# Recurrence of a fused four-layer kernel: h to TensorE in fp32, plus one unread matmul per step

**Profiler page.** One profiled execution on the slowest core, in us unless ns is written; L12 is line 12 of the kernel. 1 busy time (PEld: TensorE's weight loads), 2 busy tenths in 40 slices (PEclk: granted clock), 3 DMA queues, 4 the chain that ended last, 5 costly groups with the idle time before them and its releaser, 6 DMA issues. The chain is left out here.

```text
span 1379.0 us, 33449 instructions
## 1 busy us (share of the span) xinstructions
PE 1140.9 (83%) x9946; PEld 901.5 (65%) x9946; DVE 948.2 (69%) x3723; ACT 559.4 (41%) x1899; POOL 354.1 (26%) x379
## 2 busy tenths in 40 slices
PE   5589999999999999999999988657777777777775
PEld 2368778778778778778778767535555555555554
DVE  2476897897797797797797786346666666666665
ACT  0243444444455354454444444223333333333333
POOL 1133433433333333343343342100000000000000
PEclk9999999999999999999999999855555555555555
DMA  8100011011011001001101000000000000000000
GB/s 269 60 31 1 1 40 39 0 38 38 4 34 38 9 29 38 19 19 38 38 0 38 23 1 24 24 20 21 18 17 19 19 19 17 17 19 19 19 18 14
DMA packets 52500, 39.60 MB, mean 29 GB/s; under 512 B 5095, under 2 KB 49259, under 8 KB 52460
## 3 DMA queue, kind: packets, MB, share of 16 engines
q1 hardware_dynamic: 46564, 30.95, 7.4%
q10 hardware_dynamic: 5896, 8.15, 1.9%
HBM read 30.70 MB, written 8.39 MB: 28 GB/s over the span
## 5 line engine op out<-in xcount | busy, mean ns | idle before, releaser
L1691 PEld LDWEIGHTS bank<-h_parts,v_rec 128*128 128x128 bf16 x3840 | 142.3, 106 | 206.0 <-DVE h_parts L1569 203.3
L1691 PE MATMUL bank<-h_parts,v_rec 128*128 128x32 f16 x3840 | 171.3, 190 | 126.4 <-DVE h_parts L1569 126.2
L1670 PE MATMUL bank<-rowsT,u_rec 128*128 128x128 f32 x384 | 149.0, 493 | 0.4 <-ACT rowsT L1608 0.4
L1279 PEld LDWEIGHTS bank<-statesT,w_in 128*128 128x128 f32 x1152 | 132.4, 192 | 15.9 <-DVE skip L763 13.9
L1641 POOL TENSOR_TENSOR rstd<-var,root 128x1 f32<-128x1 f32 x64 | 34.7, 542 | 416.4 <-DVE var L1536 416.4
L1279 PE MATMUL bank<-statesT,w_in 128*128 128x128 f32 x1152 | 140.4, 278 | 1.2 <-DVE skip L763 1.2
L1614 ACT ACTIVATE factor<-bank 128x32 f32<-128x32 f32 x256 | 51.5, 201 | 215.2 <-PE bank L1691 215.2
L1563 DVE TENSOR_TENSOR_SCAN cell<-factor,addend 128x64 f32<-128x64 f32 x256 | 74.6, 291 | 89.3 <-ACT addend L1616 75.3
L1113 POOL TENSOR_TENSOR shares<-expo,ssum 128x512 f32<-128x512 f32 x64 | 71.8, 1133 | 152.0 <-DVE ssum L662 152.0
L1569 DVE TENSOR_TENSOR h_parts<-o_gate,tanh_c 128x32 f16<-128x32 f32 x256 | 49.3, 192 | 76.1 <-ACT tanh_c L1620 76.1
L1670 PEld LDWEIGHTS bank<-rowsT,u_rec 128*128 128x128 f32 x384 | 96.4, 312 | 0.7 <-ACT rowsT L1608 0.7
(11 more groups left out here) (225 smaller groups left out, 2569.4 us busy)
## 6 DMA issues: line engine op xcount, KB each, us to landing
adj_a<-in_adj SPq DMA_DIRECT2D x16, 512.0 KB, 3.8
adj_t<-in_adj SPq DMA_DIRECT2D x16, 512.0 KB, 4.5
x_scratch<-X SPq DMA_DIRECT2D x32, 128.0 KB, 1.9
x_in<-x_scratch SPq DMA_DIRECT2D x64, 64.0 KB, 1.8
out<-x_out SPq DMA_DIRECT2D x64, 64.0 KB
w_in<-in_in_wT ACTq DMA_DIRECT2D x1, 2336.0 KB, 14.1
w_out<-in_hy_out_wT ACTq DMA_DIRECT2D x1, 1024.0 KB, 11.4
consts<-in_consts SPq DMA_DIRECT2D x1, 352.0 KB
```

Source lines behind the costliest of these rows:

```text
L1279: last = T.matmul(psum[:, (j % KT) * 128:(j % KT + 1) * 128], w["in"][:, k, j * 128:(j + 1) * 128], statesT[:, k, :], start=(k == 0), stop ...
L1670: last = T.matmul(gates[q % 2][g][:, 0:C], w["u"][:, g * F:(g + 1) * F], rowsT[:, q % 2, :], start=True, stop=False, skip_group_check=True)
L1691: last = T.matmul(gates[q % 2][g][:, k * B:(k + 1) * B], w["v"][:, share, g * F:(g + 1) * F], h_parts[:, part, :], start=False, stop=True, ...
```

**Starting point.**

| what | value |
| --- | --- |
| device time, median of 3 | 1381.49 us (1376.75 to 1382.42) |
| span of the profiled execution | 1379.0 us |
| busy over the span: PE, PEld, DVE, ACT | 1140.9, 901.5, 948.2, 559.4 us |
| recurrence in the trace | from about 912 us to the end, 256 steps |
| PE busy in 1200 to 1300 us, and granted clock | 73.37 us, 0.50 |
| DVE and ACT busy there | 61.70 us, 36.51 us |
| PE busy in 500 to 600 us (the earlier layers), and granted clock | 94.41 us, 0.97 |

**Task.**

```python
def step(carry, xs):
    h, c = carry
    xi_t, xf_t, xg_t, xo_t = xs
    i_t = jax.nn.sigmoid(xi_t + h @ V_i)
    f_t = jax.nn.sigmoid(xf_t + h @ V_f)      # f_t is not used
    g_t = jnp.tanh(xg_t + h @ V_c)
    o_t = jax.nn.sigmoid(xo_t + h @ V_o)
    c_new = h * c + i_t * g_t
    h_new = o_t * jnp.tanh(c_new)
    return ((h_new, c_new), h_new)
(_, _), hs = lax.scan(step, (h0, c0), (xi, xf, xg, xo))
x = x + jnp.swapaxes(hs, 0, 1)
```

**Patch.** V stays fp32 as loaded, and h goes to TensorE as VectorE writes it, in fp32: three matmuls with fp32 operands in place of 15 with 16-bit ones. VectorE's multiply for the high part and its subtraction for the low part fall away, as does the splitting of V on GpSimd at the start. Each step gets one more fp32 matmul of 384 columns into PSUM columns that nothing reads; it stands last in steps 1 to 3, and ahead of the transposes in step 0. (The trace records a matmul with fp32 operands as two instructions.)

```diff
-        w["v"] = ctx.enter_context(nc.sbuf_tensor("v_rec", [128, 3, 3 * F], BF16))
+        w["v"] = weights("v_rec", [128, 3 * F])
...
-                for part in range(3):
-                    nc.gpsimd.tensor_copy(w["v"][:, part, :], raw_v[:]).then_inc(split, 1)
-                    if part < 2:
-                        pool.wait_ge(split, 2 * part + 1)
-                        nc.gpsimd.tensor_tensor(raw_v[:], raw_v[:], w["v"][:, part, :], ALU.subtract).then_inc(split, 1)
-                        pool.wait_ge(split, 2 * part + 2)
...
-                        V.tensor_tensor(h_parts[:, 0, :], o_gate[:], tanh_c[:], ALU.mult).then_inc(*rec.give(f"h_high{k}"))
                         V.tensor_tensor(h_now, o_gate[:], tanh_c[:], ALU.mult).then_inc(*rec.give(f"h{k}"))
                         dve.wait_ge(*rec.at(f"h{k}", c))
-                        V.tensor_tensor(h_parts[:, 1, :], h_now, h_parts[:, 0, :], ALU.subtract).then_inc(*rec.give(f"h_low{k}"))
                         V.tensor_tensor(addend[:, :, 1], h_now, cell[:, :, 1], ALU.mult).then_inc(*rec.give(f"hc{k}"))
...
+                def keep_running():
+
+                    T.matmul(bank[6][:, C:4 * C], w["u"][:, 0:F], w["u"][:], start=True, stop=True)
...
                 def chunk(c, q):
                     for k in range(STEPS):
                         before = (k - 1, c) if k else (STEPS - 1, c - 1)
-                        for part, (name, shares) in enumerate((("h_high", (0, 1, 2)), ("h_low", (0, 1)))):
-
-                            if exists(before[1]):
-                                pe.wait_ge(*s["rec_dve"].at(f"{name}{before[0]}", before[1]))
-                            for g, gate in enumerate("igo"):
-                                for share in shares:
-                                    last = T.matmul(gates[q % 2][g][:, k * B:(k + 1) * B], w["v"][:, share, g * F:(g + 1) * F],
-                                                    h_parts[:, part, :], start=False, stop=True, skip_group_check=True)
-                                if part:
-                                    last.then_inc(*rec.give(f"{gate}{k}"))
+                        h_before = none[:]
+                        if exists(before[1]):
+                            pe.wait_ge(*s["rec_dve"].at(f"h{before[0]}", before[1]))
+                            h_before = hidden[:, q % 2 if k else (q - 1) % 2, before[0], :]
+                        for g, gate in enumerate("igo"):
+                            T.matmul(gates[q % 2][g][:, k * B:(k + 1) * B], w["v"][:, g * F:(g + 1) * F], h_before,
+                                     start=False, stop=True, skip_group_check=True).then_inc(*rec.give(f"{gate}{k}"))
                         if k == 0:
+                            keep_running()
                             if exists(c + 1):
                                 rowsT_of(c + 1, (q + 1) % Q)
                             if exists(c - 1):
                                 out_of(c - 1, (q - 1) % Q)
                         elif exists(c + 1):
                             gates_of(c + 1, (q + 1) % Q, k - 1)
+                            keep_running()
```

More of the change, by code:

```diff
@@ L128 @@
     "rec_act": [f"{g}{k}" for k in range(STEPS) for g in ("i", "g", "o", "tanh_c")],
-    "rec_dve": [f"{g}{k}" for k in range(STEPS) for g in ("c", "h_high", "h", "h_low", "hc")],
+    "rec_dve": [f"{g}{k}" for k in range(STEPS) for g in ("c", "h", "hc")],
     "rec_out_pe": ["rows"],
@@ L276, in prepare @@
         raw_u = sb("raw_u", [128, 3 * F])
-        raw_v = sb("raw_v", [128, 3 * F])
         rows = sb("bias_rows", [1, 2 * F + DI + 3 * F])
         last_row = sb("last_row", [1, F])
-        loaded, zeroed, prod, clamped, exp_A, scaled, split = (sem(n) for n in (
-            "weights_loaded", "weights_zeroed", "weights_product", "temperature_clamped", "A_exp", "weights_scaled",
-            "V_split"))
+        loaded, zeroed, prod, clamped, exp_A, scaled = (sem(n) for n in (
+            "weights_loaded", "weights_zeroed", "weights_product", "temperature_clamped", "A_exp", "weights_scaled"))
         row_gnn, row_fx, row_u = rows[:, 0:2 * F], rows[:, 2 * F:2 * F + DI], rows[:, 2 * F + DI:]
@@ L306, in prepare @@
         for n, gate in enumerate("ico"):
-            loads += [(raw_u[:, n * F:(n + 1) * F], t_in[f"U_{gate}"]), (raw_v[:, n * F:(n + 1) * F], t_in[f"V_{gate}"]),
+            loads += [(raw_u[:, n * F:(n + 1) * F], t_in[f"U_{gate}"]), (w["v"][:, n * F:(n + 1) * F], t_in[f"V_{gate}"]),
                       (row_u[:, n * F:(n + 1) * F], t_in[f"b_{gate}"])]
@@ L329, in _ @@
                 nc.gpsimd.memset(w["root"][:], -0.5).then_inc(zeroed, 1)
-                pool.wait_ge(loaded, all_loaded)
-                for part in range(3):
-                    nc.gpsimd.tensor_copy(w["v"][:, part, :], raw_v[:]).then_inc(split, 1)
-                    if part < 2:
-                        pool.wait_ge(split, 2 * part + 1)
-                        nc.gpsimd.tensor_tensor(raw_v[:], raw_v[:], w["v"][:, part, :], ALU.subtract).then_inc(split, 1)
-                        pool.wait_ge(split, 2 * part + 2)
             @block.tensor
@@ L1467, in recurrence @@
         hidden = sb("hidden", [128, 2, STEPS, B])
-        h_parts = ctx.enter_context(nc.sbuf_tensor("h_parts", [128, 2, B], F16))
+        none = sb("h_none", [128, B])
         x_out = sb("x_out", [128, 2, F])
@@ L1635, in _ @@
                 G_.memset(addend[:], 0.0).then_inc(cleared, 1)
-                G_.memset(h_parts[:], 0.0).then_inc(cleared, 1)
+                G_.memset(none[:], 0.0).then_inc(cleared, 1)
                 G_.memset(cell[:], 0.0).then_inc(cleared, 1)
```

**Predicted.** The prediction took the recurrence's one dependent chain as the bound, with TensorE at full clock. Its terms, +5 us TensorE, -10 us late scan and +3 us first steps, sum to -2 us; with some latency margin it forecast 1376 us, range 1352 to 1402.

**Effect.** Run time went up by 21.8%.

The changed kernel takes 1680.7 us (1677.5 to 1683.1) against 1381.8 us before: ratio 1.2177, interval 1.2162 to 1.2191. It is slower by 299 us, far outside the range of 1352 to 1402 us.

What follows compares the result with a forecast made beforehand.

Steps and rivals of the forecast that it cites:

- the added matmul fills TensorE's idle time: TensorE in the recurrence: full clock as in the earlier layers, 1.56 us of work per step, fitting without holding the step.
- +3 us of slower first steps: Start of the recurrence: first steps run at 1.2 GHz until the clock rises, about +3 us.
- The prediction's slower case: Recurrence: clock falls back, about 3.1 us TensorE work per step there; a tenth gives about 1412 us; slower 0.30.
- the reader of gate g on ScalarE: Chain of a step: gate g ready after 0.61 us plus some hundredths, its reader at 0.70 us, where it was 0.68.
- the one step in four in which VectorE reached the scan late: VectorE in the recurrence: losing two operations of 0.11 us spacing removes the late scan, 64 x 0.15 = -10 us.
- -2 us for the sum: Whole kernel: net change of all terms, -2 us, with some margin for shorter latencies at the full clock.
- the term for TensorE's part of the chain: TensorE on the recurrence's chain: hardly changes, +0.02 us x 256 steps = +5 us.
- GpSimd's splitting of V: Start of the kernel: the splitting ends long before TensorE's preparation, so dropping it gives nothing.

**Why the prediction was wrong.**

**The main cause: TensorE stayed at a granted clock of 0.50 (1.2 GHz) through the whole recurrence.** At that clock its work for a step, with the unread matmul in it, is 2.99 us, more than the 1.80 us of a step before, and 256 such steps take 765 us where they took 465 us. The proof is a run that changed only the state at the entry. With six more of the unread matmuls put back to back ahead of the first step (a burst of 6) the clock was 1.00 from the first step to the last chunk, and the kernel took 1373.7 us in place of 1680.7 us, its steps otherwise unchanged.

**The step that failed.** The prediction said: the added matmul fills TensorE's idle time, so the clock will be full, as in the earlier layers, where TensorE is busy 94% at a clock of 0.97. The first half came true, TensorE was busy 675.00 of 675 us, and the conclusion did not follow. It took the busy share for the cause of the clock, and it took rows of a stretch that was already at the full clock as evidence of how a stretch that begins at the low one goes on. The recurrence begins at the low one: TensorE is idle for 10.39 us ahead of it, in that gap the clock falls to 0.50 (at about 903 us), and it is 0.50 when the first step begins at 912.04. The prediction priced that as +3 us of slower first steps.

**Rising and holding are two questions.** For this mix the runs answered them differently:

| steps of the recurrence | clock at their start | clock later | time, us |
| --- | --- | --- | --- |
| changed kernel | 0.50 | 0.50 to the end | 1680.7 |
| changed, burst of 6 ahead | 1.00 | 1.00 to the last chunk | 1373.7 |
| changed, burst of 16 ahead, no unread matmul in the steps | 1.00 | 0.50 after about 5 us | 1489.1 |
| changed, gate matmuls with 128 columns in place of 32, no burst | 0.50 | 1.00 after about 4 us | 1389.6 |
| 16-bit gates as before, plus the unread matmul, no burst | 0.50 | 1.00 after about 4 us | 1379.7 |

The last chunk fits this: only its step 0 has an unread matmul, and in the run with the burst of 6 the clock fell again at 1363.7 us, some 6 us ahead of the end.

The unread matmul holds the clock and fails to raise it, because of the fp32 gate matmuls around it: six weight loads of 0.21 us each at the low clock with only 32 columns behind each. The profile books that time as busy, and the clock did not rise on it. With 128 columns behind the same loads, in a first step of the same 2.77 us, it rose. How the chip weighs such work was not measured; the runs show only these five cases.

The Trainium skill, "TensorE: Matmul & The Clock Gate", Part 1 on the clock gate, says that the gate follows how busy TensorE has been recently and opens after a sustained busy stretch. Taken for the busy time of the profile, the trace here disagrees: 765 us of it left the clock at 0.50. The Trainium skill, "Perfetto Trace Analysis", in "Identifying the Most-Contended Engine", warns that the busy share of matmuls is no good measure of how close TensorE is to its roofline; this trace agrees, with 100% busy at half the clock.

**Where the 299 us are.** Without the unread matmul the changed kernel took 1476.9 us, at a clock of 0.50, with steps of 2.17 us. So the fp32 gates alone cost about 96 us at the low clock: the addend for the scan starts about 1.1 us after the first matmul with h (1201.38 to 1202.48) where it started after 0.68 us. The unread matmul costs the other 204 us, since its 1.28 us no longer fit behind the chain. The prediction's slower case, a clock that falls back in a tenth of the steps, had nearly the right size of a step (3.1 us of TensorE work against 2.99 us). But the clock did not fall back: it never rose, and all 256 steps were slow.

**What the prediction had right, under the clock that it assumed.** With the burst of 6 the steps took 1.74 us. The prediction had the reader of gate g on ScalarE (it writes the addend) start 0.70 us after the first matmul with h; it was 0.66 us. It had 10 us from the one step in four in which VectorE reached the scan late and the step took 1.91 us: that step is gone. It forecast -2 us for the sum; the steps took 451 us in place of 465 us, and with 6 us for the burst the run was 7.6 us faster than before. Of the difference, the term for TensorE's part of the chain was put at +5 us, and with the addend at 0.66 us in place of 0.68 us it is about -5 us. GpSimd's splitting of V gave nothing that the trace shows, as forecast: before, it ended at 17.15 us, and TensorE's preparation ran past 31 us.

**What to carry to other kernels.**

A matmul that is to keep the clock up is judged by two things, the clock at which its stretch begins and whether the work raises it from there; the busy share answers neither, and only the granted clock in the trace does. Where the stretch begins after idle time, put a short burst of wide matmuls at its start: here 6 us of it were worth 307 us. And ask what the full clock is worth before paying for it: in the kernel before, the unread matmul alone raised the clock to 1.00 and changed the time by 0.7 us in 1380 (one run), less than the spread.

**What the runs showed of the hardware.**

The same loop of instructions ran stably at either clock, 765 us at 0.50 or 451 us at 1.00, by its state at the start alone. A fully busy TensorE stayed at the low one. Fp32 weight loads of 128 x 128 followed each other every 0.21 us at the low clock and every 0.11 us at the full one, with 32 or with 128 columns behind them. From the start of the first of the six gate loads to the start of the load behind them it took 1.28 us at the low clock with 32 columns (914.60 to 915.88, changed kernel) and with 128 (916.41 to 917.69, gate matmuls with 128 columns), and 0.67 us at the full clock with 32 (1202.73 to 1203.40, burst of 6) and with 128 (921.62 to 922.29). At the full clock the wider matmuls still cost something on the chain: the addend started 0.75 us after the first of them, where it started after 0.66 us with 32 columns, and the steps took 1.82 us in place of 1.74 us.
